# Moving the copy of the transposed attention weights from VectorE to ScalarE in a sandwich of attention and feed-forward

## The diff under test

The copy from PSUM to `attnT_sb` after a unit's transposes is an activation with the function Copy on ACT in place of a copy on DVE, in the same place of the program, and the waits on it follow. The last two parts of the tail are issued at steps 10 and 12 in place of 12 and 16.

```diff
--- before.py
+++ after.py
@@ -735,14 +735,14 @@
                             eyef[:])
                     ev[f"tp_{g}_{u}"] = mm.inc(ins)
 
-                @block.vector
-                def _(vector, u=u, upT=upT, tp_bank=tp_bank, cs=cs):
-                    kb.wait(vector, mm, ev[f"tp_{g}_{u}"])
+                @block.scalar
+                def _(scalar, u=u, upT=upT, tp_bank=tp_bank, cs=cs):
+                    kb.wait(scalar, mm, ev[f"tp_{g}_{u}"])
                     nc_ = len(cs) * 128
-                    ev[f"te_{g}_{u}"] = ve.inc(vector.tensor_copy(
+                    ev[f"te_{g}_{u}"] = ac.inc(scalar.activation(
                         attnT_sb[:, upT * SL:upT * SL + nc_],
-                        pb[tp_bank][:, 0:nc_]))
-                kb.bank_set([tp_bank], [(ve, ve.v)])
+                        pb[tp_bank][:, 0:nc_], AF.Copy))
+                kb.bank_set([tp_bank], [(ac, ac.v)])
 
             def unit_av(u, qsub, h):
                 up = u % 3
@@ -753,7 +753,7 @@
 
                 @block.tensor
                 def _(tensor, u=u, up=up, qsub=qsub, h=h, b_av=b_av, cs=cs, c0=c0):
-                    kb.wait(tensor, ve, ev[f"te_{g}_{u}"])
+                    kb.wait(tensor, ac, ev[f"te_{g}_{u}"])
                     kb.wait(tensor, ve, ev[f"vp_{g}_ev3"])
                     if h % 8 == 0:
                         kb.bank_wait(tensor, [b_av])
@@ -1023,8 +1023,8 @@
                                         nrow0 + (tt + 1) * 128, :]), 16)
                         ev[f"xload_{g + 2}"] = qal[g % 2].v
 
-            pending_tail[0] = [(2, tail_a), (6, tail_b), (12, tail_c1),
-                               (16, tail_c2)]
+            pending_tail[0] = [(2, tail_a), (6, tail_b), (10, tail_c1),
+                               (12, tail_c2)]
 
         if pending_tail[0] is not None:
             for _, _fn in pending_tail[0]:
```

## What the kernel has to compute

```python
def attn(x, wq, wk, wv, wo):          # 16 heads of 64, window 256
    q, k, v = proj(wq), proj(wk), proj(wv)        # blocks of 256 tokens
    k2 = concat(previous block of k, this block of k)   # v2 likewise
    scores = where(mask, q @ k2.T / sqrt(64), neg)
    return (softmax(scores) @ v2) @ wo.T

def ffn(x, theta, phi, theta_noise, phi_noise):
    real = x @ cos(theta + theta_noise)
    imag = x @ sin(phi + phi_noise)
    return sqrt(real * real + imag * imag)

x = x + layernorm(attn(layernorm(x), wq, wk, wv, wo))
x = x + layernorm(ffn(layernorm(x), theta, phi, theta_noise, phi_noise))
```

## Baseline

| what | before |
|---|---|
| time, median of 2 runs | 3978.05 us (3975.32 to 3980.78) |
| the profiled execution's own time | 3979.56 us |
| its span, slowest core | 3977.8 us |
| spans of the 8 cores | 3938.6 to 3977.8 us |
| PE busy | 3189.7 us (80%) |
| DVE busy | 1659.2 us (42%) |
| ACT busy | 1367.8 us (34%) |
| chain that ended last, by engine | PE 68%, DVE 19%, issue 5%, DMA 4%, ACT 3% |
| copy of the transposed weights (L742) | 512 on DVE, 253.6 us busy, 525 ns each |
| ACT table loads in the exponential's sections (L711) | 256, 328.4 us busy, 1283 ns each |

### Its profile

How to read it: one execution, slowest core, us unless ns; L and a number is a source line. 1 busy time by engine, 2 the same in 40 slices (tenths; PEclk the granted TensorE clock), 3 DMA queues, 4 the chain that set the end, 5 groups by cost and what they waited for, 6 DMA issues and landing times.

```text
span 3977.8 us, 51849 instructions; the slowest of 8 cores (3938.6 to 3977.8 us)
## 1 busy us (share of the span) xinstructions
PE 3189.7 (80%) x19680; PEld 2122.9 (53%) x19808; DVE 1659.2 (42%) x3600; ACT 1367.8 (34%) x2176; POOL 111.7 (3%) x215
## 2 busy tenths in 40 slices
PE   0019888989888898988889897988889898888985
PEld 0016556556565555656555555655555665556562
DVE  2323336162634526263351617254361725436162
ACT  3443234242423424242342324243332424233241
POOL 1100000000000000000000000000000000000000
PEclk6557988989899898989899798989989898998987
DMA  6773331504233240523325141423315042331503
GB/s 215 253 268 133 127 127 64 211 22 176 100 127 135 78 191 30 182 86 128 127 70 204 65 172 62 170 106 117 138 64 200 34 170 106 118 137 64 199 24 137
DMA packets 54162, 511.25 MB, mean 129 GB/s; under 512 B 5792, under 2 KB 5920, under 8 KB 28576
## 3 DMA queue, kind: packets, MB, share of 16 engines
q1 hardware_dynamic: 23536, 241.58, 16.9%
q0 software_dynamic: 30384, 266.35, 16.8%
HBM read 465.97 MB, written 41.94 MB: 128 GB/s over the span
## 4 chain that ended last, share of the span: by engine, by line
PE 68%; DVE 19%; issue 5%; DMA 4%; ACT 3%; DVEq 0%; POOL 0%; ACTq 0%; SPq 0%; POOLq 0%
PE pb L516 34%; PE pb L461 18%; PE pb L669 5%; PE pb L769 5%; DVE attn_sb L700 5%; DVE stats L697 5%; PE pb L659 3%; DVE ao_sb L807 2%; PE pb L731 2%; DMA wsc<-pl 2%; PE pb L401 1%; DVE attnT_sb L742 1%; DVE sc L841 1%; ACT fmh L414 1%; PE pb L352 1%
## 5 line engine op out<-in xcount | busy, mean ns | idle before, releaser
L697 DVE TENSOR_REDUCE stats<-pb 128x1 f32<-128x384 f32 (+2 forms) x512 | 269.6, 527 | 825.1 <-PE pb L669 825.1
L769 PE MATMUL pb<-v_sb,attnT_sb 128*128 128x64 f32 x2880 | 486.9, 313 | 102.5 <-DVE attnT_sb L742 100.6
L769 PEld LDWEIGHTS pb<-v_sb,attnT_sb 128*128 128x128 f32 x2880 | 445.1, 229 | 177.6 <-issue 173.1
L711 ACT ACT_TABLE_LOAD x256 | 328.4, 1283 | 538.8 <-DVE attn_sb L700 538.5
L461 PE MATMUL pb<-fmh,slot0h 128*128 128x256 bf16 x1024 | 279.8, 273 | 259.3 <-DMA slot0l<-wsc 259.3
L516 PE MATMUL pb<-slot2h,fmh 128*128 128x512 bf16 x961 | 364.2, 379 | 14.2 <-ACT ao_sb L898 13.4
L516 PE MATMUL pb<-slot2l,fmh 128*128 128x512 bf16 x976 | 369.9, 379 | 1.6
L516 PE MATMUL pb<-slot2h,fml 128*128 128x512 bf16 x977 | 370.3, 379 | 0.8
L461 PE MATMUL pb<-fmh,slot1h 128*128 128x256 bf16 x960 | 275.0, 286 | 88.4 <-DVE sc L841 88.4
L700 DVE TENSOR_SCALAR attn_sb<-pb,stats 128x384 f32<-128x384 f32 (+2 forms) x512 | 303.5, 593 | 56.7 <-DVE stats L697 2.3
L414 ACT ACT_TABLE_LOAD x32 | 41.1, 1283 | 798.2 <-PE pb L401 798.2
(11 more groups left out here) (114 smaller groups left out, 4696.7 us busy)
## 6 DMA issues: line engine op xcount, KB each, us to landing
slot0h<-wsc SPq DMA_DIRECT2D x33, 2048.0 KB, 10.9
slot1h<-wsc SPq DMA_DIRECT2D x33, 2048.0 KB, 10.4
slot0l<-wsc POOLq DMA_DIRECT2D x33, 2048.0 KB, 13.0
slot1l<-wsc POOLq DMA_DIRECT2D x33, 2048.0 KB, 12.8
slot2h<-wsc SPq DMA_DIRECT2D x33, 2048.0 KB, 10.4
slot2l<-wsc POOLq DMA_DIRECT2D x33, 2048.0 KB, 12.4
x_sb<-x POOLq DMA_DIRECT2D x32, 512.0 KB, 6.1
y<-sc POOLq DMA_DIRECT2D x32, 512.0 KB, 3.8
```

What stands on the lines that cost most here:

```text
L697: ev[f"mx_{g}_{uu}"] = ve.inc(vector.reduce_max(stats[:, P + up:P + up + 1], kept, axis=AX.X))
L711: ev[f"ex_{g}_{uu}"] = ac.inc(scalar.activation(attn_sb[:, up * SL:up * SL + (c1 - c0 + 1) * 128], attn_sb[:, up * SL:up * SL + (c1 - c0 + ...
L769: ins = tensor.matmul(pb[b_av][:, (h % 8) * DH:(h % 8 + 1) * DH], lhsT, rhs, start=(first_in_bank and ci == 0), stop=(last_in_bank and ci ...
```

## On the chip

Run time went up by 10.8%.

| what | before | after |
|---|---|---|
| time, median | 3976.84 us (10 runs) | 4451.44 us (11 runs, 4393.2 to 4591.01) |
| ratio of the runs left for it | 1 | 1.1079 (95% interval 1.1041 to 1.1118) |
| the profiled execution's own time | 3979.56 us | 4396.16 us |
| DVE busy | 1659.2 us (42%) | 1430.2 us (33%) |
| ACT busy | 1367.8 us (34%) | 2266.0 us (52%) |

The median of after takes in runs in which the cores of one die were held at a lower clock than the others; the ratio and the numbers of the experiments leave those out, and by the ratio the kernel takes about 3976.84 x 1.1079 = 4406 us.

What follows compares the result with a forecast made beforehand. The prediction took ACT to bound the attention stage: 16 pairs 99 us, square roots 4.6, filling and draining about 6, together about 110 against 82 us; 28 x 16 = 450 us more gives 4430 us, likely 4340 to 4520.

Steps and rivals of the forecast that it cites:

- One load per section, not per change of function: On ACT, every scalar section brings a 1.283 us table load; each new copy is its own section, so 512 more loads.
- ACT sets the pace: 6.2 us per pair of units, 110 us per attention stage of a block: Attention stage: three loads, two exponentials, two copies and hand-overs hold ACT 6.2 us per pair; stage about 110 against 82 us.
- 28 us per block, 450 us in all: Attention stage growing from 82 to about 110 us in each row block, 28 x 16 = 450 us over 16 blocks.
- the stage's end: Attention stage counted to the reciprocal, 82.0 us before, about 110 after, with about 6 us for filling and draining.
- a little cheaper: The first block of each of two sequences was expected to lose slightly less than 28 us; no size given.
- The tail's new places bring nothing: The tail's earlier places move DVE work that is no longer scarce, so they gain nothing.
- If the copies got no load of their own, about 3950 us: Strongest rival: ACT needs 3.3 us per pair, under 4.08; about 3950 us. No own chance; within 2% had 0.04.
- DVE's relief buys little: Two copies per pair leave DVE, but sit beside the pace-setting loop of PE scores and DVE maximum and subtraction; little gain.

## Afterwards

### Why the prediction was right, and where a step of it was off

The main cause is the table load that each new section on ACT brings: 512 copies, 512 loads of 1283 ns, 656.9 us of ACT. The kernel became 1.1079 times as long, about 4406 us; 4430 us was forecast, with 4340 to 4520 as the range.

**One load per section, not per change of function.** Right. Before, 128 sections of plain copies had had 128 loads, and so did the new ones. Without moving any copy, an extra section per unit with a one-column copy made the kernel 5.4% slower. With the copies put into the exponentials' own section, all still on ACT, 1.108 fell to 1.031. The Trainium skill, "ScalarE: Activation LUTs", section "What ACT_TABLE_LOAD costs", gives about 1283 ns for the load, and every load in these traces has 1283 ns. The same page of the Trainium skill, section "Table sets: the hidden batching unit", says that cheap functions such as copy are in every set; by that alone a copy next to an exponential would need no load. The traces agree where both stand in one section, and not where the copy has a section of its own.

**ACT sets the pace: 6.2 us per pair of units, 110 us per attention stage of a block.** Right: 6.04 us and 111.0 us, against 4.08 us at the full clock and 82.0 us before. ACT was busy for 100.53 of 111.40 us.

**28 us per block, 450 us in all.** A little too much: the two times differ by about 429 us, 26.8 us for each of the 16 blocks, and between the slowest cores of the two profiles a block grew by 25.3 us. The term that was mis-sized is the stage's end. The 82.0 us before end at the first of two reciprocals; DVE still had to scale the first half of the attention output (3.16 us) before the second, as its timeline in the kernel before shows (L799 is the reciprocal, L807 the scaling):

```profile
2023.18 3.16 DVE L807 TENSOR_SCALAR ao_sb<-pb,stats 128x64 f32<-128x64 f32 x16
2026.25 0.24 DVE L799 RECIPROCAL stats<-stats 128x16 f32<-128x16 f32 x1
```

In the changed kernel, with the copies off its queue, DVE has done that work before the last product, and the 111.0 us end at the second reciprocal:

```profile
2222.13 0.24 DVE L799 RECIPROCAL stats<-stats 128x16 f32<-128x16 f32 x1
2222.48 3.16 DVE L807 TENSOR_SCALAR ao_sb<-pb,stats 128x64 f32<-128x64 f32 x16
2234.05 0.25 DVE L799 RECIPROCAL stats<-stats 128x16 f32<-128x16 f32 x1 [8.41 <-PE pb L769]
```

From the stage's start to the second reciprocal it is 85.4 us before and 111.0 us after. The first blocks of the two sequences, which were thought a little cheaper, lost more than the others: 29.0 and 31.9 us, against 24.5 us on average.

**The tail's new places bring nothing.** Nearly: put alone into the kernel before, they took 0.9929 of its time (0.9903 to 0.9955).

**If the copies got no load of their own, about 3950 us.** This step was wrong. With no load beyond one per pair, except in the three last sections of a block, the kernel took 4113 us. The sum of ACT's work per pair (3.3 us in the prediction) is under 4.08 us, but it leaves out the order on ACT: copies stand in line behind the tail's square roots (a load, then 1.91 us; the pair there 11.0 us in place of 6.4) and, at the stage's end, behind loads with nothing to hide them. With the last four units' copies back on DVE the ratio was 1.0228, with those after the square roots too 1.0073, while 24 of 32 copies were still on ACT. So the table loads are the main cause and the copies' place in line, with the loads that stand there, the second. The last 0.7% were not taken apart.

**DVE's relief buys little.** Right, as far as these kernels show: DVE's busy time fell by 229 us, but no kernel with copies on ACT was faster than the one before, and with the copies in the exponentials' section the pairs at the full clock took 4.08 and 4.49 us in turn, no better than the 4.08 us before. PE's wait for the copy rose from 100.6 us, when DVE made it, to 413.6 us.

### What to carry to other kernels

Before moving a small operation to ACT, count the table loads in the trace per section of the program, not per function: a 0.49 us copy cost 1.77 us here. Writing it into a section that has its load already removes most of that. Then look at what else stands in that engine's line: a sum of busy time per step says whether the engine is full, not how long a copy waits behind a square root, nor how long the loop through the other engines is where PE's clock is down.

### What had not been expected

Taking loads away did not pay evenly. Going from three sections on ACT per pair to one took 17.8 us off a block (253.6 to 235.8). On cores 4 to 7 the first load less was worth 6.8 us of that and the second 10.9, though by ACT's own work the first was worth more: where PE had the full clock, a pair went from 6.04 us with three sections to 4.62 with two and to 4.08 and 4.49 in turn with one. With two sections many pairs did not have the full clock; at 0.56 of it one took 7.41 us, although ACT was busy for only 4.56 us of it. Why the clock fell with two loads per pair and hardly with one is not shown, nor how much of the second load's price is the clock and how much its place in the loop, behind the wait for DVE.

In the changed kernel the clock cost the pairs nothing. The clock granted to PE in the stage was 0.68 on average after, and 0.83 before, but the pairs in the window at 2164 to 2212 us kept an average of 6.04 us, ACT's time, even where PE had 1.2 GHz throughout (length; busy us of PE, PEld, DVE, ACT and POOL; granted clock, 0.50 of the full one; DMA):

```profile
2182.24:2188.28 6.04, 6.04 (x29) 4.81 (x28) 2.26 (x4) 5.96 (x9) 0.00 (x0) 0.50 0.00 0
```

In the kernel before, a pair that took 4.08 us at the full level of 2.4 GHz took 6.15 us at 1.2 GHz:

```profile
1984.45:1990.60 6.15, 6.15 (x30) 4.81 (x29) 3.95 (x7) 2.62 (x7) 0.00 (x0) 0.50 0.00 1
```
